# Forming V's low half on GpSimd and scaling the row sums' reciprocals on ScalarE in a two-layer transformer kernel

### Which function is being tuned?

```python
q = rope((x @ wq.T + bq).reshape(b, s, 16, 128))
k = rope((x @ wk.T + bk).reshape(b, s, 16, 128))
v = (x @ wv.T + bv).reshape(b, s, 16, 128)
attn = einsum('bihd,bjhd->bhij', q, k) / sqrt(128)
attn = softmax(where(causal, -inf, attn))
o = einsum('bhij,bjhd->bihd', attn, v).reshape(b, s, 2048)
return o @ wo.T + bo + residual
```

### What was edited?

Before, ScalarE copied V from PSUM (where `o_bank` lies) to its high half, and DVE read V from PSUM again and subtracted the high half. In the kernel after, ScalarE makes a second copy of V, in float32 in SBUF, and GpSimd subtracts the high half from it, behind the low halves of the next unit's Q and K. DVE's multiplication of the four reciprocals of the row sums by 64 becomes an activation on ScalarE, ahead of the first high half of the probabilities, which waits for it on a semaphore. TensorE's wait ahead of `weigh` is for the two copies of the next unit's V and for the low half of its own.

```diff
+        v32 = sb("v32", [P, S], F32)
+        rscaled = sb("rscaled", [P, 2, TPB], F32)
@@ gpsimd
             def rotate(u):
+                if u >= 2:
+                    pool.wait_ge(g_vl, u - 1)
...
+            def low_v(u):
+                b, h, p = head(u)
+                pool.wait_ge(a_vh, u + 1)
+                pool.tensor_tensor(vl[:, p, :], v32[:, :], vh[:, p, :], ALU.subtract).then_inc(g_vl, 1)
+
             def step(s):
                 if there(s + 1):
                     rotate(s + 1)
                     low_qk(s + 1)
+                if there(s):
+                    low_v(s)
@@ scalar
             def high_p(u, q):
                 if q == 0:
-                    act.wait_ge(d_rinv, 2 * u + 2)
+                    act.wait_ge(d_rinv, u + 1)
+                    act.activation(rscaled[:, p, :], rinv[:, p, :], ACT.Copy, scale=P_SCALE).then_inc(a_rinv, 1)
+                    act.wait_ge(a_rinv, u + 1)
...
-                               ACT.Copy, scale=rinv[:, p, q:q + 1]).then_inc(a_ph, 1)
+                               ACT.Copy, scale=rscaled[:, p, q:q + 1]).then_inc(a_ph, 1)
             def high_v(u):
                 act.wait_ge(t_v, u + 1)
-                act.activation(vh[:, p, :], o_bank[:, :], ACT.Copy, scale=1 / (X_SCALE * W_SCALE)).then_inc(a_vh, 1)
+                if u:
+                    act.wait_ge(g_vl, u)
+                act.activation(vh[:, p, :], o_bank[:, :], ACT.Copy, scale=1 / (X_SCALE * W_SCALE))
+                act.activation(v32[:, :], o_bank[:, :], ACT.Copy, scale=1 / (X_SCALE * W_SCALE)).then_inc(a_vh, 1)
@@ vector
                 dve.reciprocal(rinv[:, p, :], psum_row[:, p, :]).then_inc(d_rinv, 1)
-                dve.wait_ge(d_rinv, 2 * u + 1)
-                dve.tensor_scalar(rinv[:, p, :], rinv[:, p, :], P_SCALE, None, ALU.mult).then_inc(d_rinv, 1)
...
-                                         scalar=rinv[:, p, q:q + 1], in1=row_parts[q][:, :, 0, :],
+                                         scalar=rscaled[:, p, q:q + 1], in1=row_parts[q][:, :, 0, :],
...
-            def low_v(u):
-                b, h, p = head(u)
-                dve.wait_ge(a_vh, u + 1)
-                dve.scalar_tensor_tensor(out=vl[:, p, :], in0=o_bank[:, :], scalar=1 / (X_SCALE * W_SCALE), in1=vh[:, p, :],
-                                         op0=ALU.mult, op1=ALU.subtract).then_inc(d_vl, 1)
...
                     inverse(s)
-                    low_v(s)
@@ tensor
             def weigh(u):
-                pe.wait_ge(d_vl, min(u + 2, UNITS))
+                pe.wait_ge(a_vh, min(u + 2, UNITS))
+                pe.wait_ge(g_vl, u + 1)
```

More of the change, by code:

```diff
@@ L251, in sandwich @@
         d_pl = sem("d_pl")
-        d_vl = sem("d_vl")
+        g_vl = sem("g_vl")
+        a_rinv = sem("a_rinv")
         d_rinv = sem("d_rinv")
```

### What did one profiled run look like?

How to read it: one execution, slowest core, us unless ns; L and a number is a source line. 1 busy time by engine, 2 the same in 40 slices (tenths; PEclk the granted TensorE clock), 3 DMA queues, 4 the chain that set the end, 5 groups by cost and what they waited for, 6 DMA issues and landing times.

```text
span 742.8 us, 10976 instructions
## 1 busy us (share of the span) xinstructions
PE 568.5 (77%) x3859; PEld 344.3 (46%) x3864; DVE 580.8 (78%) x1164; ACT 387.4 (52%) x783; POOL 390.4 (53%) x311
## 2 busy tenths in 40 slices
PE   4567987888889867699976776897995686784494
PEld 1233655555556545466653333453552453542352
DVE  6778878778778999588879999988567587559543
ACT  5345766766756656466674435335434335572242
POOL 5376787788877746477754666520144111044121
PEclk8678999999999989899999999998998899997587
DMA  7304466433433425444434223011001110000000
GB/s 263 113 1 101 105 115 112 95 61 69 58 62 71 65 51 126 76 73 72 72 72 93 82 61 85 1 43 43 12 1 28 29 30 0 1 1 0 0 29 29
DMA packets 101270, 44.59 MB, mean 60 GB/s; under 512 B 89568, under 2 KB 94048, under 8 KB 101216
## 3 DMA queue, kind: packets, MB, share of 16 engines
q1 hardware_dynamic: 101216, 43.91, 27.5%
HBM read 21.86 MB, written 1.05 MB: 31 GB/s over the span
## 4 chain that ended last, share of the span: by engine, by line
DVE 37%; POOL 18%; PE 16%; issue 13%; ACT 11%; SPq 3%; DMA 1%; POOLq 0%; DVEq 0%; ACTq 0%
PE bank L1218 13%; POOL rr L461 8%; POOL rr L460 7%; DVE parts L898 3%; ACT parts L599 3%; DVE turned L1046 2%; DVE turned L883 2%; DVE turned L885 2%; PE bank L1383 2%; DVE y L797 2%; SPq L368 2%; DVE nrm L797 2%; DVE turned L1055 2%; DVE stage L1075 2%; DVE stats L783 2%
## 5 line engine op out<-in xcount | busy, mean ns | idle before, releaser
L491 POOL TENSOR_TENSOR qkl<-turned,qkh 128x512 f16<-128x512 f32 (+1 forms) x44 | 58.3, 1325 | 179.2 <-ACT qkh L677 179.2
L460 POOL TENSOR_TENSOR rr<-turned 64x512 f32<-64x512 f32 x64 | 86.6, 1354 | 62.2 <-DVE turned L885 58.4
L590 ACT ACTIVATE bank<-bank,nmax 128x128 f32<-128x128 f32 (+3 forms) x128 | 64.1, 501 | 69.4 <-DVE nmax L874 69.0
L898 DVE SCALAR_TENSOR_TENSOR parts<-bank,rinv,parts 128x128 f16<-128x128 f32 (+3 forms) x128 | 68.4, 548 | 39.4 <-ACT parts L599 39.4
L677 ACT ACTIVATE qkh<-turned 128x512 f16<-128x512 f32 (+1 forms) x44 | 27.7, 629 | 108.3 <-DVE turned L1055 108.3
L461 POOL TENSOR_TENSOR rr<-turned 64x512 f32<-64x512 f32 x64 | 81.1, 1267 | 3.7
L468 POOL TENSOR_TENSOR qkl<-rr,qkh 128x512 f16<-128x512 f32 x64 | 72.8, 1154 | 19.0 <-ACT qkh L607 16.7
L1055 DVE SCALAR_TENSOR_TENSOR turned<-bank,turned 128x512 f32<-128x512 f32 (+1 forms) x44 | 30.0, 681 | 46.5 <-PE bank L1218 21.4
L1218 PE MATMUL bank<-pT,vh 128*128 128x512 f16 (+3 forms) x256 | 56.4, 310 | 12.5 <-DMA pT<-parts 6.3
L1218 PE MATMUL bank<-xTh,wkh 128*128 128x512 f16 x128 | 51.0, 398 | 16.9 <-DVE turned L885 14.5
L599 ACT ACTIVATE parts<-bank,rinv 128x128 f16<-128x128 f32 (+3 forms) x128 | 60.2, 524 | 6.1 <-DMA pT<-parts 5.7
(11 more groups left out here) (203 smaller groups left out, 1751.6 us busy)
## 6 DMA issues: line engine op xcount, KB each, us to landing
xa<-in_codes SPq DMA_DIRECT2D x32, 128.0 KB, 2.7
stage<-in_packed SPq DMA_DIRECT2D x12, 256.0 KB, 2.6
stage<-in_scales SPq DMA_DIRECT2D x96, 32.0 KB, 2.1
stage<-in_wqT SPq DMA_DIRECT2D x4, 512.0 KB, 4.6
stage<-in_wkT SPq DMA_DIRECT2D x4, 512.0 KB, 5.1
stage<-in_wvT SPq DMA_DIRECT2D x4, 512.0 KB, 4.1
stage<-in_woT SPq DMA_DIRECT2D x4, 512.0 KB, 4.2
pT<-parts SPq DMA_TRANSPOSE x128, 2.8
```

Of the source, the lines that this page charges most:

```text
L460: pool.tensor_tensor(rr[low, w, :], cos_a[part], sin_b[part], ALU.subtract)
L491: pool.tensor_tensor(il[n % 2][0:rows, :], inter[0:rows, n % 2, :], ih[n % 2][0:rows, :], ALU.subtract).then_inc(g_il, 1)
L590: act.activation(row, row, ACT.Exp, bias=nmax[:, p, q:q + 1], accum_out=psum_row[:, p, q:q + 1]).then_inc(a_exp, 1)
L898: dve.scalar_tensor_tensor(out=row_parts[q][:, :, 1, :], in0=row_bank[q][:, 0:(q + 1) * P].rearrange("p (k n) -> p k n", n=P), scalar=rinv ...
```

### How fast was the old version?

| what | value |
|---|---|
| time, median of 3 runs | 743.25 us (740.44 to 744.71) |
| the profiled execution's own time | 744.64 us |
| its span in the profile | 742.8 us |
| busy PE / DVE / ACT / POOL | 77% / 78% / 52% / 53% |
| chain that ended last, by engine | DVE 37%, POOL 18%, PE 16%, issue 13%, ACT 11% |
| DVE, low half of V: 32 instructions, median | 691 ns each |

### What was predicted before the run?

It took a loop through GpSimd, ScalarE and DVE, not an engine's load, to set the period in most steps of the first attention. Sum: 743.25 + 2.3 (output-bias steps) + 0.9 (late steps) = 746.5 us, range 742 to 753 us.

### Did it help?

Change in run time: +0.63%.

| | before | after |
|---|---|---|
| time, median | 744.3 us (740.44 to 745.72) | 747.12 us (746.44 to 750.04) |
| ratio of after to before | | 1.0063, 95% interval 1.0041 to 1.0085 |
| span of the profiled execution | 742.8 us | 746.9 us |

By the ratio the kernel after is slower by 0.63%, 3.1 to 6.3 us by its interval; the two medians alone lie 2.8 us apart, and the two profiled spans, one execution each, 4.1 us.

A forecast was written before the change was run, and what follows sets the result against it.

The forecast's parts named there:

- The work taken off DVE gains nothing: First attention, most steps: DVE waits 1.34 us for ScalarE's probabilities, so work leaving DVE shortens nothing and lengthens that wait.
- The additions fit into a plain step's idle time: ScalarE before the second Q/K high half: copy 0.59 plus tiny activation 0.3, 0.9 us against 0.93 us idle; step unchanged.
- GpSimd's subtraction fits in a plain step: GpSimd in a plain step: the subtraction lasts 1.15 us and fits into its idle 1.91 us.
- The two steps with the output bias cost 1.15 us each: Steps where GpSimd adds the output bias: its queue has no gap, so each grows by 1.15 us, 2.3 us together.
- One or two late steps, 0.9 us in all after what later waits absorb: Steps where DVE carries layernorm work and ScalarE runs late: additions count in full, 0.9 us in all after later waits.
- The rival, a tiny activation of 0.6 us with its round trip: ScalarE: 0.6 instead of 0.3 us overruns idle time by 0.26 us in 32 steps, 8.3 us more, 755 us; slower 0.42.
- The likeliest class, within half a per cent: Whole kernel: time within half a per cent of before, chance 0.48, against faster 0.10 and slower 0.42.

### Why was the prediction nearly right, and which step was mis-sized?

The main cause of the loss is that the added work lands in the few steps in which its engine has no idle time for it, and is free in nearly all others. The first attention runs as 32 units in a pipeline of steps, and its progress is read at the start of the second Q/K high half that ScalarE makes in each step. There the kernel after lies 6.45 us behind the kernel before at unit 22; 2.43 us are given back in the next two units, and 4.05 us are left at the last one. The profiled spans differ by 4.1 us. With DVE doing V's low half again in just the two steps where GpSimd adds the output bias, the lag fell to 4.05 us at unit 22 and to 1.74 us at the last unit. With six further steps done the old way as well, in which ScalarE had no idle time, the rest went away too: unit 22 lay 0.23 us and the last unit 0.11 us before that of the kernel before. The time was then 744.37 us, with a ratio of 1.0022 (0.9994 to 1.0050).

- **The work taken off DVE gains nothing: right.** The prediction said that DVE waits for ScalarE's probabilities anyway. DVE's busy time fell by 31.8 us, and its idle time ahead of the low halves of the probabilities rose from 39.4 to 91.3 us. Over six plain steps in a row the loop took 57.03 us before (units 25 to 31, 324.57 to 381.60 us) and 57.05 us after.
- **The additions fit into a plain step's idle time: right, with more room than was thought.** The prediction set 0.9 us of new ScalarE work against 0.93 us of idle time. The work costs 0.48 us for the copy and 0.25 us for the tiny activation, 0.73 us, since instructions that follow each other start before the one ahead has ended. Idle time went from 0.93 to 0.31 us. The Trainium skill says in Perfetto Trace Analysis, Optimizing Scalar/DVE Operations, that part of an instruction's profiled latency, its write acknowledgement, overlaps with the next instruction. The trace agrees on the overlap, as the 0.60 us copy is followed after 0.48 us and the 0.37 us tile after 0.26 us; that it is the write acknowledgement, no run here shows. A third copy of V in every unit, 0.48 us more, lengthened a plain step by only 0.05 to 0.08 us, so about 0.4 us of room was left and not 0.31 us.
- **GpSimd's subtraction fits in a plain step: right.** It took 1.16 us, predicted 1.15 us, and GpSimd's idle time fell from 1.91 to 0.79 us. The Trainium skill says in the GPSIMD Engine Reference, Engine selection, that GpSimd is about twice as slow as VectorE on elementwise work with two inputs; here it was 1.16 us from SBUF against 0.69 us for DVE's old form, which read V from PSUM, 1.7 times. That cost nothing in the plain steps.
- **The two steps with the output bias cost 1.15 us each: right.** They cost 1.14 and 1.12 us, and nothing any more when DVE did V's low half there.
- **One or two late steps, 0.9 us in all after what later waits absorb: the term that was mis-sized.** Late steps are those in which ScalarE goes into the second Q/K high half without idle time. The prediction counted too few of them, though the trace of the kernel before shows six that pay: steps 0, 1 and 18 to 21. Behind the first two the kernel after is 1.13 us late, and the four others add 2.94 us, 0.73 to 0.74 us each, so 4.07 us came in. What was given back got only a word and no size: it was 2.43 us, in two units. Net that is 1.64 us instead of 0.9 us; with 2.26 us from the steps with the bias and 0.15 us that crept in over the other steps it makes up the 4.05 us, against 3.2 us predicted. That the sum came so near is in part luck: more than four times the 0.9 us came in, and a stretch that the prediction did not name took more than half of it back.
- **Two steps that look late and are not alike.** Steps 22 and 23 show no idle time just ahead of the second Q/K high half either. In step 22 of the kernel before, ScalarE waits 2.97 us for a transpose a little earlier, ahead of the first tile of the probabilities, and the additions fall into that wait. In step 23 only 0.15 us of waiting lies between V's high half and the second Q/K high half, and that path grew from 1.02 to 1.48 us.
- **What was given back.** Behind step 20 SyncE's queue issues a block of weight loads, and the next transposes of probabilities wait behind it. Four parts make up the 2.43 us. ScalarE's delay of 0.73 us in step 21 lies in the shadow of that block. The block itself began only 5.36 us later where ScalarE was 5.72 us late, 0.36 us less: DVE, free of V's low half, starts the first low half of the probabilities 0.13 us after ScalarE's second Q/K high half starts, and 0.50 us after it before, so that the transposes can begin sooner. With V's low half back on DVE in that step this gain was 0.01 us, and in the three other kernels without it 0.33 to 0.37 us; it is the one place found where DVE's relief showed. The block lasted 18.24 us and 18.74 us before, 0.50 us less, but over the kernels before and after and the four variants it took 18.20 to 18.74 us, and 18.46 us with the old way in the eight steps, so no link with the change shows. The stretch from the block to unit 24, with step 23 in it, took 16.27 us and 17.11 us before, 0.84 us less, and goes with TensorE's granted clock (last section). Whether that clock follows from the change was not tested.
- **The rival, a tiny activation of 0.6 us with its round trip: wrong.** It held the queue for 0.25 us in the late steps, and no idle time shows between it and the tile that waits for it. With the multiplication back on DVE and all else as after, the loss fell only from 3.51 to 2.97 us up to unit 18, and from 6.45 to 4.89 us up to unit 22.

The predicted time, 746.5 us with a range of 742 to 753 us, held the measured 747.12 us. The likeliest class, within half a per cent, is not settled by the measurement: 0.63% lies above it, and its interval of 0.41% to 0.85% reaches into it.

### What carries over to other kernels?

Taking work off the engine with the highest busy share gains nothing where that engine waits, in the same loop, for the one that gets the work: look at the wait ahead of its next instruction first. Price an addition step by step and not by a typical step: list the steps in which the receiving engine shows too little idle time between the added work and the instruction that closes the loop, since these pay, and move work in the others alone. Take an addition's cost from the distance between starts in a back-to-back stretch, not from the duration, and ask whether a queue behind the paying steps absorbs part of it.

### What did the hardware show that was not expected?

**ScalarE's queue.** A 128x4 activation that the next instruction reads and waits for through a semaphore delayed that instruction by only 0.25 us, hardly more than its own 0.21 us.

**The granted clock after a wait.** With the multiplication back on DVE, the last unit came 1.1 us earlier than ScalarE's part explains. The stretches behind the block of loads differ in TensorE's granted clock. These are the kernel before (first two lines) and the one with the multiplication on DVE; the columns are the length, busy time and instructions of PE, PEld, DVE, ACT and POOL, the granted clock as a share of full speed, the DMA share and GB/s.

```profile
302.00:307.00 5.00, 1.77 (x5) 0.74 (x6) 2.26 (x4) 1.50 (x3) 0.53 (x1) 0.66 0.65 123
307.00:311.00 4.00, 4.00 (x23) 2.67 (x22) 2.40 (x6) 1.71 (x5) 2.88 (x3) 0.57 0.62 115
```

```profile
305.00:310.00 5.00, 1.95 (x12) 0.91 (x11) 1.92 (x4) 1.85 (x4) 2.27 (x2) 1.00 0.57 128
310.00:313.00 3.00, 3.00 (x26) 1.94 (x25) 3.00 (x7) 1.67 (x6) 1.62 (x2) 1.00 0.64 144
```

TensorE does little work in the first line of each pair, while it waits for transposes. In the kernel before, the clock is near the 1.2 GHz level in the busy stretch that follows (0.57); with the multiplication on DVE it stays at 2.4 GHz (1.00), and the low clock lies ahead of the wait (0.59 from 300 to 305 us).

All six kernels, in the order of the stretch from the end of the block of loads to unit 24; the clock is the mean of the 6 us that begin 5 us behind the block:

| kernel | block to unit 24, us | granted clock |
|---|---|---|
| multiplication back on DVE | 14.84 | 1.00 |
| a third copy of V | 15.08 | 1.00 |
| after | 16.27 | 0.73 |
| DVE forms V's low half in steps 10, 12 | 16.28 | 0.72 |
| before | 17.11 | 0.55 |
| the old way in eight steps (V's low half on DVE there) | 17.51 | 0.58 |

The length falls as the clock rises, in three groups, and does not go with the work on ScalarE: the kernel with the tiny activation taken away and the one with a copy more are both at 1.00. So a difference of one or two microseconds between two traces can arise in this stretch without following the amount of work that an edit moves. That the clock alone causes it is not shown, as no run changed the clock by itself. For this reason the experiments above are read at units 2, 18 and 22 too, ahead of this stretch.
